# Dense network in five batches (7, 7, 7, 7, 4 chunks) in place of four of eight, the last with a PSUM bank for each piece

## What was changed

The dense network takes batches of seven chunks (224 columns) and a last one of four (128 columns). The fourth batch's first five pieces run in chunks 29 (two), 30 (two) and 31 (one), with a second place for a piece in layer 2 of a chunk; its last two pieces follow the loop, ahead of the last batch. The last batch's seven pieces each write a bank of their own, and a piece waits for the copies of the layer before it, not for the copy of the piece before it. VectorE's wait before a slot of the sums is used again moves into `sums`.

```diff
-BATCH_CHUNKS = 8
+BATCH_CHUNKS = 7
+BATCH_FIRST = (0, 7, 14, 21, 28, CHUNKS)
+BATCHES = len(BATCH_FIRST) - 1
 NB = BATCH_CHUNKS * B
-BATCHES = CHUNKS // BATCH_CHUNKS
...
         PIECES = T1 + T2 + 1
-        MLP_AT = {BATCH_CHUNKS * (m + 1) + 1 + piece: (m, piece) for m in range(BATCHES - 1) for piece in range(PIECES)}
-
-        def pieces_before(c):
-
-            return sum(step < c for step in MLP_AT)
+        MLP_AT = {(BATCH_FIRST[m + 1] + 1 + piece, 0): (m, piece) for m in range(BATCHES - 2) for piece in range(PIECES)}
+        MLP_AT.update({(CHUNKS - 3 + piece // 2, piece % 2): (BATCHES - 2, piece) for piece in range(T1 + 1)})
+
+        def batch_of(c):
+            return max(m for m in range(BATCHES) if BATCH_FIRST[m] <= c)
+
+        def columns_of(m):
+            return slice(BATCH_FIRST[m] * B, BATCH_FIRST[m + 1] * B)
+
+        def mlp_bank(m, piece):
+
+            bank = (*hb, zd[:, 0], zd[:, 1], acc[LAYER_NO[1, CHUNKS - 1] % ACC_RING], misc)[piece] if m == BATCHES - 1 else misc
+            return bank[:, 0:(BATCH_FIRST[m + 1] - BATCH_FIRST[m]) * B]
+
+        def copied_before(m, piece):
+
+            if m < BATCHES - 1:
+                return PIECES * m + piece
+            return PIECES * m + (T1 if piece < T1 + T2 else T1 + T2)
+
+        def batch_sums(sums, m):
+            return flat(sums[:, m % 2, 0:BATCH_FIRST[m + 1] - BATCH_FIRST[m]])
+
+        def pieces_before(c, place):
+
+            return sum(at < (c, place) for at in MLP_AT)
...
             def sums(c):
-                m, k = c // BATCH_CHUNKS % 2, c % BATCH_CHUNKS
+                batch = batch_of(c)
+                m, k = batch % 2, c - BATCH_FIRST[batch]
+                if k == 0 and batch >= 2:
+                    dve.wait_ge(mlp_done, PIECES * (batch - 2) + T1)
...
             def mlp(m, piece):
-                out = misc[:, 0:NB]
+                out = mlp_bank(m, piece)
+                width = out.shape[1]
                 if m == 0 and piece == 0:
                     pe.wait_ge(mlp_loaded, 16 * len(MLP))
                 if piece == 0:
-                    pe.wait_ge(r01_summed, BATCH_CHUNKS * (m + 1))
-                    pe.wait_ge(r2_summed, BATCH_CHUNKS * (m + 1))
-                if m + piece > 0:
-                    pe.wait_ge(mlp_copied, PIECES * m + piece)
+                    pe.wait_ge(r01_summed, BATCH_FIRST[m + 1])
+                    pe.wait_ge(r2_summed, BATCH_FIRST[m + 1])
+                if m + piece > 0 and not (m == BATCHES - 1 and piece < T1):
+                    pe.wait_ge(mlp_copied, copied_before(m, piece))
...
                 for op in MATMULS[2]:
                     matmuls(2, c, op)
                     if op is P4 and c + 2 < CHUNKS:
-                        if pieces_before(c + 1) > 0:
-                            pe.wait_ge(mlp_copied, pieces_before(c + 1))
+                        if pieces_before(c, 1) > 0:
+                            pe.wait_ge(mlp_copied, pieces_before(c, 1))
                         transpose(c + 2)
+                    if op is P5 and (c, 1) in MLP_AT:
+                        pe.wait_ge(xt_copied, min(c + 3, CHUNKS))
+                        mlp(*MLP_AT[c, 1])
+            mlp(BATCHES - 2, PIECES - 2)
+            mlp(BATCHES - 2, PIECES - 1)
             for piece in range(PIECES):
                 mlp(BATCHES - 1, piece)
...
                 high(2, c, D6)
+                if (c, 1) in MLP_AT:
+                    mlp(*MLP_AT[c, 1])
                 if c + 1 < CHUNKS:
                     maps_turned(1, c + 1, src, 0, range(1, Q))
                     direct0(c + 1).then_inc(acc_copied, 1)
             out2(CHUNKS - 1)
+            mlp(BATCHES - 2, PIECES - 2)
+            mlp(BATCHES - 2, PIECES - 1)
             for piece in range(PIECES):
                 mlp(BATCHES - 1, piece)
```

More of the change, by code:

```diff
@@ L422, in _ @@
                 if c >= 1:
-                    if c // BATCH_CHUNKS >= 2 and c % BATCH_CHUNKS == 1:
-                        dve.wait_ge(mlp_done, PIECES * (c // BATCH_CHUNKS - 2) + T1)
                     sums(c - 1)
@@ L472, in mlp @@
                 if piece == 0:
-                    pe.wait_ge(r01_summed, BATCH_CHUNKS * (m + 1))
-                    pe.wait_ge(r2_summed, BATCH_CHUNKS * (m + 1))
-                if m + piece > 0:
-                    pe.wait_ge(mlp_copied, PIECES * m + piece)
+                    pe.wait_ge(r01_summed, BATCH_FIRST[m + 1])
+                    pe.wait_ge(r2_summed, BATCH_FIRST[m + 1])
+                if m + piece > 0 and not (m == BATCHES - 1 and piece < T1):
+                    pe.wait_ge(mlp_copied, copied_before(m, piece))
                 if piece < T1:
                     cols = slice(piece * P, (piece + 1) * P)
-                    nc.tensor.matmul(out, wt1d[:, cols], dense[:, m * NB:(m + 1) * NB], start=True, stop=False)
-                    nc.tensor.matmul(out, wt1[:, 0, cols], flat(sum01[:, m % 2]), start=False, stop=False)
-                    last = nc.tensor.matmul(out, wt1[:, 1, cols], flat(sum2[:, m % 2]), start=False, stop=True)
+                    nc.tensor.matmul(out, wt1d[:, cols], dense[:, columns_of(m)], start=True, stop=False)
+                    nc.tensor.matmul(out, wt1[:, 0, cols], batch_sums(sum01, m), start=False, stop=False)
+                    last = nc.tensor.matmul(out, wt1[:, 1, cols], batch_sums(sum2, m), start=False, stop=True)
                 elif piece < T1 + T2:
@@ L485, in mlp @@
                     for s in range(T1):
-                        last = nc.tensor.matmul(out, wt2[:, s, t * P:(t + 1) * P], h1[:, s, :],
+                        last = nc.tensor.matmul(out, wt2[:, s, t * P:(t + 1) * P], h1[:, s, 0:width],
                                                 start=(s == 0), stop=(s == T1 - 1))
@@ L489, in mlp @@
                     for s in range(T2):
-                        last = nc.tensor.matmul(misc[0:1, 0:NB], wt3[:, s:s + 1], h2[:, s, :],
+                        last = nc.tensor.matmul(out[0:1, :], wt3[:, s:s + 1], h2[:, s, 0:width],
                                                 start=(s == 0), stop=(s == T2 - 1))
@@ L510, in _ @@
                     matmuls(0, c + 1, FC)
-                if c in MLP_AT:
+                if (c, 0) in MLP_AT:
                     pe.wait_ge(xt_copied, min(c + 2, CHUNKS))
-                    mlp(*MLP_AT[c])
+                    mlp(*MLP_AT[c, 0])
                 if c + 1 < CHUNKS:
@@ L606, in mlp @@
                 act.wait_ge(mlp_done, PIECES * m + piece + 1)
+                src = mlp_bank(m, piece)
+                width = src.shape[1]
                 if piece < T1:
-                    last = nc.scalar.activation(h1[:, piece, :], misc[:, 0:NB], ACT.Relu, bias=bt1[:, piece:piece + 1])
+                    last = nc.scalar.activation(h1[:, piece, 0:width], src, ACT.Relu, bias=bt1[:, piece:piece + 1])
                 elif piece < T1 + T2:
                     t = piece - T1
-                    last = nc.scalar.activation(h2[:, t, :], misc[:, 0:NB], ACT.Relu, bias=bt2[:, t:t + 1])
+                    last = nc.scalar.activation(h2[:, t, 0:width], src, ACT.Relu, bias=bt2[:, t:t + 1])
                 else:
-                    last = nc.scalar.copy(y[:, m * NB:(m + 1) * NB], misc[0:1, 0:NB])
+                    last = nc.scalar.copy(y[:, columns_of(m)], src[0:1, :])
                 last.then_inc(mlp_copied, 1)
```

## What the kernel has to compute

```python
e = jnp.stack([tbl_f[ids[:, f]] for f in range(39)], axis=1)      # (1024, 39, 16)
h = e
for i, S in enumerate([128, 128, 128]):
    out = relu(einsum('bfd,bgd,fgs->bsd', e, h, Wr[i]) + b[i][None, :, None])
    if i != 2:
        h, direct = out[:, :64], out[:, 64:]
    else:
        direct = out
    outs.append(direct)
z = sum(concatenate(outs, axis=1), axis=-1)                       # (1024, 256)
h = concatenate([z, dense_ctx], axis=1)                           # (1024, 272)
h = maximum(h @ W_top1 + b_top1, 0)                               # 512
h = maximum(h @ W_top2 + b_top2, 0)                               # 256
y = h @ W_top3                                                    # 1
```

## Where the time went without the edit

| | before |
|---|---|
| time, median of 3 | 1362.03 us (1359.98 to 1364.45) |
| time of the profiled execution | 1363.58 us, span 1361.8 us |
| PE busy | 1225.3 us (90%) |
| DVE busy | 1211.6 us (89%) |
| POOL busy | 1030.4 us (76%) |
| ACT busy | 841.1 us (62%) |
| weight load of a 128x128 tile, mean | 190 ns |
| waits of PE from 80 to 1310 us, the largest | for DVE zl L370: 61.8 us, 55 times |

### Its profile

How to read it: one execution, slowest core, us unless ns; L and a number is a source line. 1 busy time by engine, 2 the same in 40 slices (tenths; PEclk the granted TensorE clock), 3 DMA queues, 4 the chain that set the end, 5 groups by cost and what they waited for, 6 DMA issues and landing times.

```text
span 1361.8 us, 13057 instructions
## 1 busy us (share of the span) xinstructions
PE 1225.3 (90%) x4272; PEld 799.0 (59%) x4272; DVE 1211.6 (89%) x933; ACT 841.1 (62%) x960; POOL 1030.4 (76%) x519
## 2 busy tenths in 40 slices
PE   0679999999999999999999999999999999999987
PEld 0345665566556666666655666666666666666654
DVE  1559999999999999999899999999999999999981
ACT  1346666766666676666667666666666666766651
POOL 7648888788878877887887788788778878774551
PEclk9889999999999999999999999999999999999997
DMA  5736665445666554556655456665445666544400
GB/s 157 163 84 123 127 126 101 100 95 98 117 128 126 113 96 88 101 113 127 121 115 99 85 96 122 127 127 106 88 96 98 123 127 122 105 93 90 95 1 1
DMA packets 78939, 143.64 MB, mean 105 GB/s; under 512 B 45326, under 2 KB 50694, under 8 KB 74775
## 3 DMA queue, kind: packets, MB, share of 16 engines
q1 hardware_dynamic: 68487, 140.16, 50.5%
q0 software_dynamic: 10240, 2.64, 2.2%
q10 hardware_dynamic: 144, 0.01, 0.0%
HBM read 138.50 MB, written 4.26 MB: 105 GB/s over the span
## 4 chain that ended last, share of the span: by engine, by line
PE 50%; POOL 17%; ACT 12%; DVE 11%; issue 6%; DMA 3%; SPq 1%; ACTq 0%; DVEq 0%; POOLq 0%
PE acc L452 17%; POOL zl L298 14%; PE acc L463 10%; PE acc L465 9%; PE acc L464 9%; ACT zh L551 7%; DVE zs L360 7%; ACT hb L554 5%; POOL xg L290 3%; DMA ly<-x_rows 2%; DVE zd L365 2%; DVE zl L370 2%; PE misc L486 1%; PE misc L481 1%; PE misc L480 1%
## 5 line engine op out<-in xcount | busy, mean ns | idle before, releaser
L298 POOL TENSOR_TENSOR zl<-zs,zh 128x1536 fp32r<-128x1536 f32 x192 | 669.7, 3497 | 224.5 <-ACT zh L551 223.3
L463 PE MATMUL acc<-zh,ws 128*128 128x512 f32 (+1 forms) x1024 | 460.1, 449 | 79.7 <-DVE zl L370 72.5
L452 PE MATMUL acc<-zp,wp 128*128 128x512 f32 (+1 forms) x960 | 445.7, 601 | 28.5 <-DVE zp L355 28.5
L290 POOL DMA_INDIRECT xg<-in_table,index x320 | 359.2, 1122 | 75.2 <-issue 65.3
L464 PE MATMUL acc<-zl,ws 128*128 128x512 f32 (+1 forms) x1024 | 407.9, 398 | 0.0
L465 PE MATMUL acc<-zh,ws 128*128 128x512 f32 (+1 forms) x1024 | 407.4, 398 | 0.0
L551 ACT CAST zh<-zd 128x1024 fp32r<-128x1024 f32 (+1 forms) x224 | 227.1, 1014 | 228.9 <-DVE zd L365 227.7
L360 DVE TENSOR_TENSOR zs<-xa,hb 128x1536 f32<-128x1536 f32 x192 | 335.7, 1748 | 9.6 <-DMA xa<-x_rows 9.6
L551 ACT CAST zh<-zs 128x1536 fp32r<-128x1536 f32 x192 | 283.4, 1476 | 77.9 <-DVE zs L360 64.5
L554 ACT ACTIVATE hb<-acc,bias 32x512 f32<-32x512 f32 (+1 forms) x384 | 248.4, 647 | 118.1 <-PE acc L465 112.1
L463 PEld LDWEIGHTS acc<-zh,ws 128*128 128x128 f32 (+1 forms) x1024 | 194.3, 190 | 194.4 <-issue 86.6
(11 more groups left out here) (32 smaller groups left out, 167.2 us busy)
## 6 DMA issues: line engine op xcount, KB each, us to landing
xa<-x_rows SPq DMA_DIRECT2D x128, 640.0 KB, 16.9
ly<-x_rows SPq DMA_DIRECT2D x96, 320.0 KB
lx<-x_rows SPq DMA_DIRECT2D x96, 160.0 KB
xg<-in_table,index POOLq DMA_INDIRECT x320, 5.8
x_rows<-xt SPq DMA_DIRECT2D x64, 40.0 KB, 1.7
wt<-in_wt SPq DMA_DIRECT2D x2, 512.0 KB, 15.8
zp<-in_w SPq DMA_DIRECT2D x1, 960.0 KB, 6.9
wt<-in_w SPq DMA_DIRECT2D x1, 960.0 KB, 9.4
```

The costliest lines, as they stand in the source:

```text
L290: nc.gpsimd.indirect_dma_start(xg[:, c % K, m, :], None, io["table"], bass.IndirectOffsetOnAxis(index[:, c, m:m + 1].bitcast(U32), 0)).the ...
L298: nc.gpsimd.tensor_tensor(zl[:, slot, 0:op.tiles], zs[:, n % POOL_RING, 0:op.tiles], zh[:, slot, 0:op.tiles].bitcast(F32), ALU.subtract).t ...
L452: last = nc.tensor.matmul(out, wp[layer][:, at + j, :], zp[0:rows, n % PLAIN_RING, j, :], start=(first and j == 0), stop=(final and j == o ...
L463: nc.tensor.matmul(out, low, zhj, start=(first and j == 0), stop=False)
```

## Expected

Bound: at the end TensorE, ScalarE and one bank taking turns; in the loop VectorE and TensorE together. From 1362.0 us, minus 10.5 at the end, plus 1 in the loop, gives 1352.5 us, range 1347.5 to 1357.

## Measured

The edit saved 0.98% of the run time.

| | before | after |
|---|---|---|
| time, median | 1363.08 us (6 runs) | 1349.48 us (6 runs, 1348.44 to 1350.78) |
| ratio | | 0.9902, 95% interval 0.9889 to 0.9915 |
| span of the profiled execution | 1361.8 us | 1347.7 us |
| last layer's last matmul starts | 1336.57 us | 1334.62 us |
| last copy of the dense network ends | 1360.16 us | 1346.06 us |

The change is 13.6 us faster by the medians and 14.1 us in the two profiled executions. Of these 14.1, 12.15 lie in the tail and 1.95 ahead of it.

What follows compares the result with a forecast made beforehand.

Steps and rivals of the forecast that it cites:

- The bound at the end: Last batch, alone at the end: TensorE, ScalarE and the single bank take turns for 21.3 us, all on the path.
- The gain at the end: Last batch after the loop: it would end at 1349.7 us, a gain of 10.5 us.
- passes of 0.17 us: Last batch: its 44 passes of 128 columns take 0.17 us each instead of 0.25, 7.5 us in all.
- two hand-offs: Last batch with banks of its own: seven hand-offs of 0.53 us shrink to two of 0.5 between layers.
- a start of the last batch 1.4 us later than before: After the last layer: the fourth batch's last two pieces run first, so the last batch starts near 1340.2 us.
- the 0.19 us of a weight load: Last batch's passes: half the columns leave about 0.12 us, but a weight load lasts 0.19, so 0.17 was taken.
- The clock: Tail: at 0.50 clock passes cost up to twice as much and the gain is about 5 us; given a quarter's chance.
- The loop: Loop: 26 pieces for 21; four or five more cost about 2 us, less narrower pieces' return: net +1 us.
- what narrower pieces give back: Loop: 224-column pieces return part of the added pieces' cost of about 2 us, leaving +1 us.
- The way to the other side: Loop pieces stall TensorE fully (5 x 2 us, plus 2), tail stays at half clock: 1369 us; slower 0.02.

## Looking back

### Why the prediction was right, and where its terms were off

**Main cause.** The kernel is 13.6 us faster because its tail, from the last matmul of the last layer to the last copy of the dense network, fell from 23.59 to 11.44 us. In one order of the steps, each of them run: filling TensorE's idle stretches in the kernel before, with matmuls that feed nothing, kept the granted clock at 1.00 and gave 5.48 us (23.59 to 18.11); banks of their own in place of the one bank, which take hand-offs out and kept the clock at 1.00 without fillers in the profiled execution, gave another 2.80 (to 15.31); halving the columns and putting the fourth batch's last two pieces ahead gave 3.87 (to 11.44). So in the profiled executions own banks alone carried 8.28 of the 12.15 us, and 5.48 us of that is what the clock was worth. Three of ten executions with own banks alone took 1360.6 to 1361.8 us, close to the kernel before, at a lower mean clock than the other seven; all six of the changed kernel took 1348.4 to 1350.8. The narrow batch and the two pieces ahead of it thus seem to make the gain dependable too; that was argued from times and mean clocks, not traced. The shares depend on the order: taken out of the changed kernel, the banks cost 6.75 us, 3.78 of it clock.

**The bound at the end.** The prediction said that the tail was a chain of TensorE, ScalarE and one bank taking turns, all on the path. That was right: the time follows the tail in every run.

**The gain at the end.** It forecast 10.5 us, from passes of 0.17 us, two hand-offs, and a start of the last batch 1.4 us later than before. The tail measured 12.15. Of the 1.65 us beyond the forecast 1.35 lie in the last batch, which took 8.15 us from its first matmul to the end of its last copy where 9.5 was reckoned, and 0.3 in its start (2.90 us after the last layer's end at 1335.01, against 3.2 forecast). The batch's 44 passes (a matmul here is recorded as two) were over-sized: the first layer's take 1.06 us for six, 0.176 each, the second layer's 0.99 for eight, 0.124 each, together with the third's some 6.7 us where 7.5 was reckoned. The reason for its caution, that a pass could not go below the 0.19 us of a weight load, is refuted: eight loads of a second-layer piece take 0.97 us, 0.12 each, so the 190 ns of one row is how long one lasts and not how often one can start.

```profile
1342.66 0.97 PEld L510 LDWEIGHTS zd<-h,wt 128*128 128x128 f32 x8 [0.65 <-ACT h L639]
```

**The clock.** The prediction took full clock for the likeliest case, because the work is denser, and gave a quarter's chance to half clock, with the gain cut to 5 us. Full clock came, and the runs show that it hangs by little. With one bank again it fell and the tail was 18.19 us; with the fourth batch's last two pieces left out it fell and the tail was 14.61. What the prediction did not see is that the clock was itself a term of the old tail, 5.48 us of the 21.3 it called hand-offs and matmuls: it read 0.25 us a pass at full clock from one row, and put the rest down to turns. Its sum did not suffer, because it added up the new tail at full clock and took that from the measured old one, so the 5.48 us came along unnamed: the number was right for a reason that it did not give. The Trainium skill's page "TensorE: Matmul & The Clock Gate", section "Part 1: The HAM clock gate", has the default state of TensorE throttled, with activity releasing the throttle. The fillers agree, 0.50 turning to 1.00 with the same useful work. A filling of idle stretches of only 0.56 and 1.87 us was enough for that.

**The loop.** The prediction added 1 us for five more pieces. From the start of chunk 7's last sum to that of chunk 31's the changed kernel took 935.38 us; the kernel before with own banks, whose loop is that of the kernel before, took 935.08, and with fillers 935.07. So in these executions the loop costs 0.3 us, and the sign was right. The two others have a handicap, though: in chunks 12 to 15 the clock fell twice to 0.50 in each of them, and those chunks took 121.0 us, against 120.0 in the kernel before, where it did not fall there. By this estimate the old loop without its falls is 1.0 us shorter, and the change's loop costs 1.3. The parts were not as told. The prediction priced a 256-column piece at 0.44 us and took about 1 us off in all for what narrower pieces give back. In steady chunks the sums show 39.35 us without a piece, 39.76 with one of 256 columns and 39.60 with one of 224: 0.41 against 0.25, which gives back 0.16 a piece and 3.2 us over the twenty ahead of chunk 27. The sums of chunks 7, 27 and 31, first after the change, then with own banks alone:

```profile
400.39 1.03 DVE L438 TENSOR_REDUCE sum<-r 128x32 f32<-128x512 f32 x1
...
1192.28 1.03 DVE L438 TENSOR_REDUCE sum<-r 128x32 f32<-128x512 f32 x1
...
1335.77 1.02 DVE L438 TENSOR_REDUCE sum<-r 128x32 f32<-128x512 f32 x1 [4.84 <-ACT r L583]
```

```profile
399.67 1.03 DVE L421 TENSOR_REDUCE sum<-r 128x32 f32<-128x512 f32 x1
...
1195.47 1.02 DVE L421 TENSOR_REDUCE sum<-r 128x32 f32<-128x512 f32 x1
...
1334.75 1.01 DVE L421 TENSOR_REDUCE sum<-r 128x32 f32<-128x512 f32 x1 [5.11 <-ACT r L562]
```

To chunk 27 the changed loop is 3.9 us ahead (791.89 against 795.80). Of that, 2.0 is the pieces by the prices above (seventeen at 0.41 against twenty at 0.25), 1.0 the two falls of the clock, and 0.9 stays unexplained. From there on, where two chunks carry two pieces, the change gives back 4.2 (143.49 against 139.28). One place where it does is seen in chunk 30: ScalarE waits 2.28 us for the piece's matmuls, its copy, maps and another cast come before the cast that VectorE needs, and VectorE waits 2.29 us:

```profile
1290.07 0.45 ACT L639 ACTIVATE h<-misc,bt 128x224 f32<-128x224 f32 x1 [2.28 <-PE misc L506]
1290.54 1.96 ACT L583 ACTIVATE hb<-acc,bias 32x512 f32<-32x512 f32 x3
...
1295.78 1.23 DVE L392 TENSOR_TENSOR zl<-zd,zh 128x1024 fp32r<-128x1024 f32 x1 [2.29 <-ACT zh L580]
```

That the second piece in a chunk is what costs, rather than the first, was not tried.

**The 1.95 us ahead of the tail are not the change's.** The kernel before's own profiled execution took 936.96 us for the same stretch of the loop, 1.9 more than the two others with the same loop. Its clock fell at other places and once more often: in chunks 20 to 23 twice, at 2.0 us more than own banks alone took there, and in chunks 26 to 28 once, at 1.0 us more. The five profiled executions with the changed loop show no fall between 102 and 1292 us, and the three with the old loop two or three each; that this is the change's doing was not tried. The eight profiled executions reach chunk 7's last sum anywhere from 398.4 to 403.1 us, whatever their loop.

**The way to the other side.** It wanted each loop piece to stall TensorE by its full length and the tail to stay at half clock, 1369 us. The loop piece measured 0.25 us; half clock was near, and would have made the gain 5 to 9 us, not a loss.

### To carry to other kernels

Read the granted clock of a serial tail before pricing its matmuls, and price each row at its own level: here the lower level was 5.5 of 23.6 us and hid as long matmuls. A chain that hands one PSUM bank to and fro costs the waits and, through TensorE's idle time, the clock as well, so free banks at the end of a kernel were worth more here than the hand-offs they save. Useful work from an earlier batch in the gap ahead of a tail can pay twice, as the two pieces did here (3.2 us slower without them, though they are work), and a run with fillers that feed nothing tells what part is clock. Look at the single executions too: a clock that held in the one that was profiled may fall in another.

### What the runs showed of the hardware

- Short idle stretches moved the clock. With one bank and 128 columns, TensorE had idled only 0.46 to 0.54 us at a time in its tail (four times) when the clock fell from 1.00 to 0.50, after the second piece. The clock fell in the kernel with 128 columns and 1.91 us idle ahead of the batch, and not in the one with 256 columns and 1.87 us idle, both with banks of their own. Whether the width or the instant of the idle stretch decides that stays open, and the latter kernel may not hold the clock in every execution.
- The length of an idle stretch alone does not decide. In two kernels with the same loop TensorE waited 1.78 and 1.79 us in the same place of the same chunk. The clock fell in the first (the kernel before) and not in the second (own banks alone):

```profile
941.04 0.47 PE L463 MATMUL acc<-zh,ws 128*128 128x512 f32 x1 [1.78 <-DVE zl L370]
942.80:945.20 2.40, 2.40 (x7) 1.85 (x6) 2.40 (x3) 1.01 (x1) 2.38 (x2) 0.50 1.16 215
```

```profile
941.05 0.47 PE L471 MATMUL acc<-zh,ws 128*128 128x512 f32 x1 [1.79 <-DVE zl L378]
942.80:945.20 2.40, 2.40 (x11) 1.79 (x10) 2.40 (x3) 1.31 (x2) 2.38 (x2) 1.00 1.13 203
```

- A low clock can stay for a while under dense work: with the two pieces left out TensorE was busy 5.88 of 6.00 us from 1338.10 on, and the grant went from 0.69 to 0.50 in it. It stayed at 0.50 from 1339.60 to 1348.80, 8.74 of 9.20 us busy.
- A pass of 128 columns costs 0.124 us in a second-layer piece and 0.176 in a first-layer piece at full clock; which of the first layer's operands makes the difference was not tried.
- ScalarE's copy shrinks less than the columns: 0.47 us for 256, 0.45 for 224, 0.37 for 128. The Trainium skill's page "ScalarE: Activation LUTs", section "What ACT_TABLE_LOAD costs", gives about 280 ns plus 0.833 ns a column for such an instruction. That makes 0.49 us for 256 columns and 0.39 for 128, an estimate from the page's figures, and the trace agrees within 0.02.
